# Deformable-convolution loads issued one chunk earlier, and all corner tiles made ahead of the third layer's outputs

**Profiler page.** How to read it: one execution, slowest core, us unless ns; L and a number is a source line. 1 busy time by engine, 2 the same in 40 slices (tenths; PEclk the granted TensorE clock), 3 DMA queues, 4 the chain that set the end, 5 groups by cost and what they waited for, 6 DMA issues and landing times. The chain is left out here.

```text
span 4044.9 us, 73484 instructions
## 1 busy us (share of the span) xinstructions
PE 3545.2 (88%) x24988; PEld 1092.0 (27%) x25016; DVE 3117.7 (77%) x3139; ACT 712.0 (18%) x779; POOL 2182.2 (54%) x1159
## 2 busy tenths in 40 slices
PE   3865899999999968998777659999999999599969
PEld 2232122222222213443222212222222222144423
DVE  5868788888888866776466878888888888477754
ACT  1366000000000022112434630000000000211134
POOL 3373677877778752221015637787777778322200
PEclk8987999999999989999888879999999999799989
DMA  5877999999999962000887879999999999401016
GB/s 161 215 293 285 303 320 312 312 315 313 312 314 309 316 207 69 24 24 0 227 223 210 335 267 306 309 313 312 308 312 317 311 314 312 159 25 30 12 42 185
DMA packets 294443, 933.84 MB, mean 231 GB/s; under 512 B 47320, under 2 KB 80160, under 8 KB 292256
## 3 DMA queue, kind: packets, MB, share of 16 engines
q1 hardware_dynamic: 293440, 931.38, 72.8%
q10 hardware_dynamic: 864, 0.54, 0.0%
HBM read 742.92 MB, written 153.41 MB: 222 GB/s over the span
## 5 line engine op out<-in xcount | busy, mean ns | idle before, releaser
L1663 DVE SCALAR_TENSOR_TENSOR arena<-ps,arena 128x1024 f32<-128x1024 f32 x1536 | 1789.6, 1217 | 268.0 <-PE ps L1244 227.2
L845 POOL TENSOR_TENSOR arena<-arena 128x1024 f32<-128x1024 f32 x768 | 1664.3, 2188 | 554.6 <-PE ps L1270 301.8
L1270 PE MATMUL ps<-arena,wq 128*32 128x512 f32 (+1 forms) x10752 | 1320.2, 602 | 8.1 <-POOL arena L845 8.1
L1244 PE MATMUL ps<-arena,sel 108*128 108x512 bf16 (+1 forms) x3072 | 842.8, 384 | 25.8 <-DVE arena L1593 13.9
L1270 PEld LDWEIGHTS ps<-arena,wq 128*32 128x32 f32 (+1 forms) x10752 | 272.5, 109 | 683.1 <-issue 615.7
L1244 PEld LDWEIGHTS ps<-arena,sel 108*128 108x128 bf16 (+1 forms) x3072 | 205.8, 97 | 929.6 <-DVE arena L1663 552.3
L1317 PE MATMUL ps<-arena,conv1T 128*128 128x512 f32 x768 | 352.6, 621 | 107.5 <-POOL arena L477 83.9
L1006 ACT ACTIVATE arena<-ps 128x512 f32<-128x512 f32 x128 | 76.5, 598 | 2053.1 <-PE ps L1270 2053.1
L472 POOL TENSOR_TENSOR arena<-arena 128x576 f32<-128x576 f32 x32 | 46.3, 1447 | 539.1 <-DVE arena L472 439.7
L1317 PE MATMUL ps<-arena,conv2T 128*128 128x512 f32 x768 | 335.5, 593 | 0.0
L808 POOL TENSOR_TENSOR X<-arena 128x1024 f32<-128x1024 f32 x32 | 77.7, 2427 | 324.2 <-DVE arena L1570 324.2
(11 more groups left out here) (182 smaller groups left out, 2445.3 us busy)
## 6 DMA issues: line engine op xcount, KB each, us to landing
arena<-offset_halves SPq DMA_DIRECT2D x768, 512.0 KB, 7.5
arena<-padded_images SPq DMA_DIRECT2D x1024, 164.8 KB, 5.7
padded_images<-arena SPq DMA_DIRECT2D x128, 528.0 KB, 5.4
arena<-padded_images SPq DMA_DIRECT2D x128, 494.2 KB, 6.3
arena<-in_x_dram SPq DMA_DIRECT2D x88, 384.0 KB, 9.3
arena<-arena SPq DMA_DIRECT2D x64, 438.4 KB, 7.5
offset_splits<-arena SPq DMA_DIRECT2D x32, 768.0 KB, 4.0
arena<-corners SPq DMA_DIRECT2D x128, 148.5 KB, 2.8
```

What stands on the lines that cost most here:

```text
L845: po.tensor_tensor(A[x % NA], cf[t % NCF], window(1 + kind, b, tap), ALU.mult)\
L1244: last = nc.tensor.matmul(banks(2 * (n % RING) + h), sel[0:k_rows, tap, b % GP, :], st[kind][e][0:k_rows, PX1 * h:PX1 * h + PX1], start=Tr ...
L1270: last = nc.tensor.matmul(rows(banks(6 + b % 2))[C * q:C * q + C], weights, source, start=of_unit < 2, stop=of_unit >= NITEMS // GB - 2)
L1663: stt(out=A[x % NA], in0=rows(banks(2 * (n % RING), 2)), scalar=0.0, in1=window(1 + kind, b, tap), op0=ALU.max, op1=ALU.mult).then_inc(dve ...
```

**Timings so far.**

- time, median of 3 runs: 4043.98 us (4027.56 to 4049.63)
- the profiled execution: 4046.7 us, span 4044.9 us, mean granted clock 0.939
- PE (TensorE matmul) busy: 3545.2 us, 88%
- DVE (VectorE) busy: 3117.7 us, 77%
- POOL (GpSimd) busy: 2182.2 us, 54%
- ACT (ScalarE) busy: 712.0 us, 18%
- bytes moved by DMA: 933.84 MB, mean 231 GB/s

**Computes.**

```python
x = x + _L0_conv_ref(_gn(x), ...)   # depthwise 3x3 with weights drawn from the means, and products
x = x + _L1_conv_ref(_gn(x), ...)   # deformable 3x3, below
x = x + _L2_conv_ref(_gn(x), ...)   # Haar wavelet, depthwise 3x3, 1x1, 3x3, gelu, inverse Haar; below
x = x + _L3_conv_ref(_gn(x), ...)   # sign, 3x3, PReLU, 1x1 skip

# L1: the offsets are clipped to [-1, 1]
off = jnp.clip(conv2d(x, w_off, b_off, pad=1, dil=1), -1.0, 1.0)
samp = gather(y0, x0) * w00 + gather(y0, x0 + 1) * w01 + gather(y0 + 1, x0) * w10 + gather(y0 + 1, x0 + 1) * w11
out = jnp.einsum('bckhw,ock->bohw', samp, w_def.reshape(w_def.shape[0], C, K * K))

# L2: the four pixels of each 2 x 2 block, "corners" in the kernel, are mixed
a, b, c, d = xb[:, :, :, 0, :, 0], xb[:, :, :, 0, :, 1], xb[:, :, :, 1, :, 0], xb[:, :, :, 1, :, 1]
ll, ch, cv, cd = (a + b + c + d) * 0.5, (a + b - c - d) * 0.5, (a - b + c - d) * 0.5, (a - b - c + d) * 0.5
t = _conv2d(t, dw_w, dw_b, groups=C4, pad=1)
t = _conv2d(t, pw_w, pw_b, groups=1, pad=0)
t = _conv2d(t, cv_w, cv_b, groups=1, pad=1)
t = jax.nn.gelu(t, approximate=False)
```

**Change tried.** Two parts. In the wavelet layer `CORNERS_BY` becomes 8 for every quarter: ScalarE and VectorE make all eight corner tiles before the first quarter's outputs. `CORNERS_FOR` stays, so the queue stores and loads in the same order as before.

In the deformable layer, only the order of SyncE's queue around the end of the first part changes. The store of the last rows, the waits behind it, and the first loads of the second part (`load_splits(0, ...)`, `load_images(0, ...)`) move from the pass of chunk 15 (ahead of the halves of chunk 14) to the pass of chunk 14 (behind the halves of chunk 13, ahead of the splits of chunk 14). The first six coefficient loads, and the waits for the stored halves, move from behind the last store of product terms (`store_splits(1, 15)`) to ahead of it, with a new wait on `prods_ready`.

```diff
-        CORNERS_BY = [min(2 * n + 5, NS) for n in range(N2)]
+        CORNERS_BY = [NS] * N2
...
                 for i in range(N0 + 1):
                     if i + 2 < N0:
                         store_images(i + 2)
-                    if i == N0 - 1:
+                    if i == N0 - 2:
                         for k, tile in ((2, E[1]), (3, F[1])):
                             n = LW if k == 2 else LW - 1
                             sy.dma_start(img_d[k, :, (H + 1) * LW:(H + 1) * LW + n], tile[:, R0 * LW:R0 * LW + n])\
                               .then_inc(last_rows_stored, 16)
+                    if i:
+                        store_halves(i - 1)
+                    if i == N0 - 2:
                         hold(sy, last_rows_stored, 16 * 2 * (g + 1))
                         for u in range(2):
                             hold(sy, imgs_stored[u], IMG0 * (1 + N0 // 2 * (g + 1)))
...
                         load_splits(0, g * N0, 0)
                         load_images(0, g * N0, 0)
-                    if i:
-                        store_halves(i - 1)
+                    if i == N0:
+                        for u in range(2):
+                            hold(sy, halves_stored[u], HLV0 * (1 + N0 // 2 * (g + 1)))
+                        hold(sy, prods_ready, 1 + N0 * (g + 1))
+                        for s in range(STEPS):
+                            load_coefficients(0, g * N0, 0, s)
                     if i < N0:
                         store_splits(0, i)
                     if i:
                         store_splits(1, i - 1)
-                for u in range(2):
-                    hold(sy, halves_stored[u], HLV0 * (1 + N0 // 2 * (g + 1)))
-                for s in range(STEPS):
-                    load_coefficients(0, g * N0, 0, s)
```

**Forecast.** TensorE was taken to bound both changed places only in part, each having a wait in it. From 4044 us, less 28.8 us in the wavelet layer, plus 3 us in the deformable layer: 4018 us, range 4004 to 4036.

**Outcome.** Change in run time: -0.5%.

The changed kernel took 4018.4 us (median of 5 runs, 4012.78 to 4027.86), the kernel before 4037.87 us beside it (5 runs in all, 4027.56 to 4049.63). The ratio is 0.995, 95% interval 0.993 to 0.9969: half a per cent less time, 20 us, with 12.5 to 28 us as bounds, so the difference is small but clear of the noise. The profiled execution took 4027.86 us, with a span of 4026.1 us against 4044.9 us.

What follows compares the result with a forecast made beforehand.

Steps and rivals of the forecast that it cites:

- 28.8 us gained in the wavelet layer: Wavelet layer, both groups: 24.2 us of TensorE's wait plus some 2.3 us a group of slow clock would go.
- 3 us lost in the deformable layer: Deformable layer, both groups: GpSimd would start 2 us later a group behind the queued product store; 3 us booked in all.
- The wait in the wavelet layer: TensorE's waits for the third quarter's factors, 12.55 and 11.64 us in the two groups, would go whole: 24.2 us.
- The slow clock behind the wait: Wavelet layer: the 48 matmuls after TensorE's idle time, 23.00 us against 20.6 at full clock, would save some 2.3 us a group.
- ScalarE's late copy: Wavelet layer: ScalarE's copy of the first quarter's bank would come about 6 us later, an estimated 1 us ahead of need.
- The worst case of the forecast: Late bank copy stalls TensorE, cancelling the gain, and the queued product store costs 6 us a group: 4056 us; slower, chance 0.04.
- GpSimd's late start: Deformable layer: the product store GpSimd needs queues behind six 512 KB loads, some 8 us of traffic; start 2 us later a group.
- The splits and images loaded a chunk earlier: Deformable layer: loading these a chunk earlier would release nobody.
- The earlier coefficients: Deformable layer: the first coefficient loads, issued behind the last product store, could go some 2.5 us sooner.

**Why the prediction was right, and which term of it was too small.**

**The outcome.** The change made the kernel 20 us faster (ratio 0.995, 0.993 to 0.9969); forecast were 26 us, as 28.8 us gained in the wavelet layer less 3 us lost in the deformable layer. The main cause is the corner tiles: with them alone moved ahead the kernel took 4002.14 us against 4038.06 us, ratio 0.9926 (0.9907 to 0.9944), 30 us less by the ratio. The rest of the change, the new order of the loads in the deformable layer, costs time: alone it gave 1.0017 (1.0006 to 1.0027), 7 us more. That the measured 4018.4 us fell on the forecast 4018 us is luck: the gain was 6 us smaller than forecast, and the kernel before, over five runs, had a median 6 us under the 4044 us from which the forecast counted.

**The wait in the wavelet layer.** Forecast was that TensorE's waits of 12.55 us and 11.64 us behind its first two quarters go whole, since VectorE's sixth and seventh tiles no longer stand behind the first quarter's outputs. They did: 96 matmuls ran through in 43.59 us in the second group, and 0.33 us of wait was left in the first. With only the corner tiles moved ahead they ran through in both groups, in 44.42 and 43.14 us. VectorE had made the two late tiles 24.2 us after the issue of the stores before them; now it is 5.65 us, which is the store itself, so the buffers had been free for some 18.5 us. The margin was thinner than forecast: the third quarter's factors were put 3.4 us ahead of TensorE's need, and came some 1.5 us ahead of it in the second group.

**The slow clock behind the wait.** Forecast were 2.3 us more a group, because the 48 matmuls behind the wait took 23.00 us instead of 20.6 us. The stretches of the kernel before, the wait, the matmuls just behind it and the next ones (columns: length, busy time of each engine, granted clock, DMA share, GB/s), show the same:

```profile
3521.40:3533.00 11.60, 0.00 (x0) 0.00 (x0) 4.85 (x9) 2.27 (x4) 4.61 (x4) 0.60 0.62 203
3533.00:3537.50 4.50, 4.49 (x6) 1.96 (x7) 0.00 (x0) 0.00 (x0) 1.77 (x2) 0.52 0.89 219
3537.50:3556.00 18.50, 18.50 (x45) 8.22 (x44) 9.11 (x11) 1.37 (x2) 8.74 (x7) 1.00 0.16 42
```

The granted clock fell to the lower of its two levels, 1.2 GHz (0.5 of full speed), while TensorE idled (0.60 as the mean of the wait), stayed there for the first 4.5 us of work (0.52) and was full after that. In the changed kernel it stays at 1.00 where the wait was:

```profile
3503.00:3515.00 12.00, 12.00 (x29) 5.32 (x28) 9.35 (x15) 3.56 (x6) 5.53 (x5) 1.00 0.60 190
3515.00:3527.00 12.00, 12.00 (x29) 5.32 (x28) 7.14 (x9) 0.69 (x1) 6.56 (x5) 1.00 0.45 120
```

The Trainium skill, "TensorE: Matmul & The Clock Gate", Part 1, says that the array's default state is throttled and that activity releases it; these stretches agree.

Together, the wavelet layer of the first group (up to the fourth layer's first matmul) fell from 452.45 us to 437.69 us, and what follows the deformable layer in the second group, to the end of the span, from 578.12 us to 562.98 us. In the four traces with the corner tiles ahead these are 437.6 to 438.5 us and 562.8 to 563.6 us, in the two without 452.5 to 452.6 us and 577.7 to 578.1 us: 14.6 and 14.8 us between the means, 29.3 us in all before rounding, where 28.8 us were forecast.

**ScalarE's late copy.** The worst case of the forecast, 4056 us, had it that ScalarE, busy with corner tiles, copies the first accumulation bank of the first quarter so late that TensorE stalls. The copy did come 6 us later as forecast, 11.54 us behind the first matmul instead of 5.52 us in the second group, and did almost no harm. But the 1 us that it was given to spare was not there in the first group: the next matmuls waited 0.33 us for it.

**The step that was mis-sized is GpSimd's late start.** The mechanism was named: the last store of product terms, for which GpSimd waits before it multiplies, now queues behind six coefficient loads. It was sized at 2 us a group, 3 us in all. It measured 6.75 us in the first group (17.40 us after the issue of the last halves, from which the coefficients are loaded, instead of 10.65) and 5.11 us in the second (17.54 instead of 12.43). So GpSimd starts about 6 us late in each group, and in time the new order of the loads cost 7 us when made alone (2.4 to 11 us), not 3 us. Two things were missed. The forecast gave some 10.5 us from the first load's issue to GpSimd's start, 8 us of them for the six loads' traffic. But from that issue to the store's landing alone 13.7 us passed: six times 512 KB and 192 KB at what the engines really moved, 145 GB/s in the first 2 us and 274 to 334 GB/s after. The store alone took 9.1 us to land, against 2.3 us in the kernel before, where no load stood ahead of it. Its row in the changed kernel (number, size, us from issue to landing):

```profile
product_splits<-arena SPq DMA_DIRECT2D x1, 192.0 KB, 9.1
```

And the first group of the kernel before started GpSimd sooner than the second, so that more was lost there; only the second group had been read.

The Trainium skill, "DMA: Bandwidth & Descriptors", section "Queues, rings and completion order", says that SyncE's transfers go over one row of rings and that each DMA engine consumes its ring in order; the store's 9.1 us behind the loads agree with it.

**How much of the late start reaches the end.** With the coefficients put behind the store again, the changed kernel went from ratio 0.995 (0.993 to 0.9969) to 0.9926 (0.9913 to 0.9939), 10 us. The same 0.9926 (0.9913 to 0.9938) came when GpSimd's wait for that store was taken away and the queue left as changed. Two different ways of taking the late start away thus give the same ratio, and the same as never having moved the loads. The intervals just overlap, so the 10 us are a rough figure; the loads moved alone, at 2.4 to 11 us, agree with it. That run had some 12 us of late start in both groups together, and between a fifth and nine tenths of it reached the end. In the traces, the second part of the deformable layer lasted 1075.06 and 1072.10 us in the first group with the late start (the change whole, and the loads alone), and 1064.57 to 1067.99 us in the three kernels that start as before: 7.4 us between the means. In the second group it is 1072.78 and 1075.85 us against 1067.06 to 1074.90 us, 2.7 us between the means, less than the scatter within the three. Starting still sooner than before, at 7.13 us and 7.21 us, brought nothing that the time shows. One reason may be that SyncE waits for the same store: in the second group it issued the seventh coefficient load, with the next images behind it, 16.79 us after the last halves, against 14.86 us in the kernel before, and GpSimd then stood 5.90 us for images. No run takes that wait away. Where the part of the late start that doesn't reach the end goes is not settled. Waits for image loads are the likely place: GpSimd's sum of them over the second part was 62.4 us before and 45.3 us after in the second group. But in the first group it grew from 76.3 to 85.6 us, and there it is 34.4 us in the kernel with only the corner tiles moved, whose GpSimd starts as before.

**The splits and images loaded a chunk earlier** were forecast to release nobody, and no run shows a gain from them: with them alone kept of the earlier loads, the ratio was that of the corner tiles alone, 0.9926.

**The earlier coefficients** were forecast to be issued 2.5 us sooner; it was 3.3 us (3.30 us after the last halves instead of 6.63). They gain nothing as long as the engine that needs them waits for a store behind them.

**What to carry to other kernels.**

A tile that an engine could make early, but that stands behind work waiting for another engine in its own program, delays everything downstream. The sign in a profile is the time between its buffer coming free and its making: some 18.5 us here (24.2 us from the issue of the store that frees it, which takes 5.65 us), for 12 us of TensorE's wait. Before moving loads ahead of a store on one queue, ask who waits for the store: six loads of 512 KB put in front of a 192 KB store moved its landing from 2.3 to 9.1 us behind its issue, and an engine that had been waiting for the loads then waited for the store. If two changes are to be made at once, time each alone; here the whole was 20 us faster, the corner tiles alone 30 us faster, and the earlier loads alone 7 us slower.

**What the runs showed that had not been expected.**

A start of GpSimd that comes 5 to 7 us late in a part of 1,070 us, in which TensorE is busy almost throughout, still showed in the time: about 10 us in both groups together, by the ratios of 0.995 and 0.9926, and 2.4 to 11 us by the run with the earlier loads alone. But the same part varied by up to 8 us between single traces of kernels with nearly the same start (1067.06 to 1074.90 us in the second group, where GpSimd starts at 11.52 to 12.43 us), so that one trace of each would not have shown it.
